# The early aggregate of a group norm's statistics moved up to cover the core's own four pieces, with fewer keep-awake products ahead of the group product

## What was changed

The early go covers the four own pieces alone (12 parts, half of the data), directly behind their statistics; the late go covers all eight others (10 parts). The copy of the reference mean moves from behind the fifth piece to behind the second. Four wide keep-awake products (behind the fifth to the eighth piece) stand ahead of the group product, not six, and between its halves stand two pairs of narrow ones, behind the statistics of the tenth and of the eleventh piece, in place of one pair behind the twelfth.

```diff
-AWAKE = range(PIECES - 7, PIECES - 1)
-
-EARLY = STATS_AT[-4]
-EARLY_SHARE = PIECE_AT[-4] / PIECE_AT[-1]
+AWAKE = range(PIECES - 7, PIECES - 3)
+
+EARLY = STATS_AT[NB]
+EARLY_SHARE = PIECE_AT[NB] / PIECE_AT[-1]
...
             over_groups(group_ps, shares[0], moments[0][:, :], start=True, stop=False)
-            pe.wait_ge(raw_done, STATS_AT[-1])
-            keep_awake(2, P)
+            for i in (PIECES - 2, PIECES - 1):
+                pe.wait_ge(raw_done, STATS_AT[i])
+                keep_awake(2, P)
             pe.wait_ge(moments_ready, 2)
...
-                if i == NB:
+                if i == 1:
                     dve.wait_ge(ref_summed, 1)
                     dve.tensor_copy(ref[:, :], ref_ps).then_inc(ref_kept, 1)
```

## The program it belongs to

```
x: (B=4, T=32, N=98, C=384) float32, G=32 groups of 12 channels, 12 heads of 32
g    = x.reshape(B, T, N, G, C // G)
norm = (g - mean(g, axis=(T, N, C // G))) / sqrt(var(g, same axes) + 1e-5)
qkv  = norm @ w_qkv.T                      # split into q, k, v
attn = softmax(causal_mask(q @ k.T * 32 ** -0.5))   # over T, for each n and head
out  = x + (attn @ v) @ w_proj.T + b_proj
```

## Where the time went without the edit

| | before |
|---|---|
| time, median of 3 runs | 129.12 us (128.8 to 129.12) |
| the profiled execution | 129.64 us, span of the slowest core 127.8 us |
| spans of cores 0 to 7 | 126.0, 125.1, 126.2, 127.1, 126.4, 127.8, 126.1, 127.4 us |
| granted TensorE clock | 0.999 to 1.000 on every core |
| busy share, slowest core (5) | PE 85%, VectorE 57%, GpSimd 47%, ScalarE 40% |
| chain that ended last, by engine | PE 82%, DMA 8%, VectorE 4% |
| first real product on core 5 | at 25.40 us, after 10.88 us in which ScalarE waited for `rstd` |
| the 12 instructions of the six wide keep-awake products | core 5: 15.62 to 22.93; core 3: 14.59 to 22.10; core 7: 15.89 to 22.11; core 0: 15.48 to 22.16 |

### Profiler output for the unedited kernel

One profiled execution on the slowest core, in us unless ns is written; L12 is line 12 of the kernel. 1 busy time (PEld: TensorE's weight loads), 2 busy tenths in 40 slices (PEclk: granted clock), 3 DMA queues, 4 the chain that ended last, 5 costly groups with the idle time before them and its releaser, 6 DMA issues.

```text
span 127.8 us, 3878 instructions; the slowest of 8 cores (125.1 to 127.8 us)
## 1 busy us (share of the span) xinstructions
PE 108.1 (85%) x1655; PEld 96.8 (76%) x1655; DVE 73.0 (57%) x164; ACT 51.4 (40%) x92; POOL 60.5 (47%) x63
## 2 busy tenths in 40 slices
PE   0010199999999997999999999999999999999990
PEld 0010145599988986999999899999898988997990
DVE  1086999388023739173738282828276869867242
ACT  4064300299566376336563526563431312122000
POOL 7459930310002777877374645454546455670000
PEclk9999999999999999999999999999999999999999
DMA  3999999900000000000000000000000031004053
GB/s 78 226 289 299 315 315 348 346 32 0 5 0 15 0 5 0 8 0 5 0 5 0 5 0 8 0 5 0 5 0 5 0 151 39 8 1 188 35 218 132
DMA packets 3377, 9.88 MB, mean 77 GB/s; under 512 B 512, under 2 KB 1440, under 8 KB 3360
## 3 DMA queue, kind: packets, MB, share of 16 engines
q1 hardware_dynamic: 3360, 9.64, 23.2%
HBM read 7.18 MB, written 2.41 MB: 75 GB/s over the span
## 4 chain that ended last, share of the span: by engine, by line
PE 82%; DMA 8%; DVE 4%; issue 1%; ACT 1%; SPq 1%; POOL 0%
PE acc L343 31%; PE acc L338 18%; PE acc L340 14%; DMA x_all<-in_x 8%; PE o_bank L374 7%; PE acc L383 6%; PE s_bank L356 6%; DVE raw L553 2%; SPq L277 1%; DVE pT_pair L515 1%; DVE x_all L528 1%; POOL rstd L682 0%; ACT oT_hi L454 0%; ACT x_all L429 0%; ACT w_hi L467 0%
## 5 line engine op out<-in xcount | busy, mean ns | idle before, releaser
L639 POOL TENSOR_TENSOR probs<-probs,peak 128x384 f32<-128x384 f32 (+1 forms) x13 | 10.8, 832 | 32.2 <-DVE peak L498 32.2
L646 POOL TENSOR_TENSOR p_pair<-probs,inv_pair 128x768 f32<-128x768 f32 (+1 forms) x13 | 19.3, 1482 | 8.3 <-DVE inv_pair L507 5.9
L496 DVE TENSOR_TENSOR probs<-s_bank,mask 128x384 f32<-128x384 f32 (+1 forms) x13 | 7.2, 556 | 23.6 <-PE s_bank L356 23.6
L343 PE MATMUL acc<-x_hi,w_hi 128*128 128x384 f32 (+2 forms) x72 | 17.2, 346 | 1.1 <-ACT x_all L429 0.8
L343 PE MATMUL acc<-x_hi,w_lo 128*128 128x384 f32 (+2 forms) x72 | 16.9, 342 | 0.0
L343 PE MATMUL acc<-x_lo,w_hi 128*128 128x384 f32 (+2 forms) x72 | 16.8, 341 | 0.0
L438 ACT ACTIVATE k_pair<-acc,k_bias,parity 128x384 f32<-128x384 f32 (+1 forms) x24 | 14.7, 673 | 4.7 <-PE acc L343 4.7
L553 DVE BATCH_NORM_STATS2 raw<-x_all 128x6 f32<-128x384 f32 (+5 forms) x22 | 12.0, 595 | 6.5 <-DMA x_all<-in_x 6.5
L383 PE MATMUL acc<-p_pair 128*128 128x384 f32 (+1 forms) x20 | 9.5, 625 | 6.8 <-DVE raw L553 6.8
L652 POOL TENSOR_TENSOR x_all<-x_all,v_bias 128x384 f32<-128x384 f32 (+1 forms) x13 | 13.2, 1015 | 3.0 <-ACT x_all L429 3.0
L343 PEld LDWEIGHTS acc<-x_hi,w_hi 128*128 128x128 f32 x72 | 12.9, 188 | 2.3 <-ACT x_all L429 1.1
(11 more groups left out here) (63 smaller groups left out, 178.5 us busy)
## 6 DMA issues: line engine op xcount, KB each, us to landing
w_raw<-in_w SPq DMA_DIRECT2D x4, 576.0 KB, 14.3
x_all<-in_x SPq DMA_DIRECT2D x3, 576.0 KB, 7.5
out<-x_all SPq DMA_DIRECT2D x3, 576.0 KB, 2.8
x_all<-in_x SPq DMA_DIRECT2D x2, 512.0 KB, 11.5
x_all<-in_x SPq DMA_DIRECT2D x1, 624.0 KB, 10.6
out<-x_all SPq DMA_DIRECT2D x3, 208.0 KB, 2.0
x_all<-in_x SPq DMA_DIRECT2D x2, 256.0 KB, 12.4
x_all<-in_x SPq DMA_DIRECT2D x1, 240.0 KB, 12.5
```

Source lines behind the costliest of these rows:

```text
L343: mm = pe.matmul(dst, ws[wi][:, KINDS.index(kind), k, e * P:(e + 1) * P], xs[xi][:, k, last - n:last], **flags)
L639: pool.tensor_tensor(p, p, peak[0:n, t % 2, :].unsqueeze(2).to_broadcast([n, H, T]), ALU.subtract).then_inc(shifted, 1)
L646: pool.tensor_tensor(p_pair[t % 2][0:n], probs[t % 2][0:n].unsqueeze(2).to_broadcast([n, H, PAIR, T]), inv_pair[0:n, t % 2].unsqueeze(3).t ...
```

## Measured

The edit cost 1.9% of the run time.

The changed kernel takes 131.91 us (median of 4 runs, 130.88 to 131.94) against 129.12 us before: ratio 1.019, 95% interval 1.015 to 1.023. It is slower, by 1.5 to 2.3%; the forecast was 128.5 us. Ratios are taken over the fast runs, each kernel against the kernel before as it ran beside it (129.12 us here, 129.69 beside the first four experiments, 129.81 beside the last), so they differ a little from quotients of the medians.

The account below looks back on a forecast made before the run. Statistics (loads, VectorE, group product) bound the kernel up to the first real product. VectorE and TensorE terms gave core 5 0.8 to 1.0 us, core 7 0.3; core 7 then ends last, -0.6 to -0.7: 128.5 us, range 128.0 to 129.2.

Parts of the forecast that it names:

- all before the first real product is won or lost once, whole: Statistics bound the kernel up to the first real product; TensorE is busy behind it, so gains ahead count once, whole.
- The VectorE term: Early go moved on VectorE, ahead of the first real product: net about -0.4 us on core 5, -0.3 on core 7.
- The TensorE term: Fewer wide products ahead of the group product: most of the 0.6 us of core 5's longer bank wait goes.
- The two halves: VectorE's early go and TensorE's keep-awake products, ahead of the first real product: together core 5 gains 0.8 to 1.0 us.
- The way to a slower kernel that was named: TensorE starts later, stays slow in the first real products on core 5: some 129.9 us; slower had chance 0.09.
- core 7 would set the end: Core 7 gains only 0.3 us, so it ends last, near 127.1 against 127.8: -0.6 to -0.7 us.

Follow-up runs that it names:

- the first four experiments: Changed kernel with one-input instructions (129.96 us), with GpSimd's splits held off (129.62 us), its keep-awake part alone (128.75 us), its early go alone (132.41 us).
- the last: Changed kernel with one-input instructions, plus each of the four wide keep-awake products waiting for one piece less: 129.35 us, ratio 0.999.

## Afterwards

### Why the prediction was wrong

A gain of 0.6 us was forecast, and the kernel became 1.9% slower. The main cause: the early aggregate was moved into the time in which GpSimd splits the own pieces (four `tensor_tensor` of 2.35 to 2.54 us each, back to back), and the small VectorE instructions behind it read two tensors from SBUF; such an instruction waits for the running GpSimd instruction to end. One such instruction, of one element a partition, took 2.42 us on the slowest core (14.60 to 17.02) in place of 0.16, and ended with GpSimd's split (17.00). With these instructions written as `tensor_scalar`, nothing else touched, they took 0.14 to 0.27 us beside the same GpSimd work and the time went from 1.019 of before to 1.001; with GpSimd's splits held off instead, the two-input ones took 0.15 to 0.22 us and the time was 0.999 of before. So about 2% hangs on this one stall.

The Trainium skill, "SBUF — State Buffer", section "Who interferes with whom", has the rule: "A DVE instruction with two SBUF inputs contends with a GpSimd instruction that reads SBUF", and one with at most one SBUF input outside the two-port modes does not. The traces agree: beside GpSimd's last split a `tensor_scalar` took 0.14 us, and a `tensor_tensor` up to 2.50.

The steps of the prediction, one by one:

- That all before the first real product is won or lost once, whole, was right for the mean: from the first real product to the end the eight cores took 101.99 us before and 101.98 changed. It does not hold for every kernel tried: that stretch was 101.39 us with the keep-awake part alone and 102.40 with one-input instructions and earlier keep-awake products, by a pause of TensorE that comes and goes with the time at which a packet of its program is loaded.
- The VectorE term, -0.4 us on core 5 and -0.3 on core 7, is the step that failed. It priced the early go at its new place by its rows at the old one (1.17 us), less what a shorter aggregate saves, and had no term for what GpSimd does beside it. The aggregate was sized rightly (0.48 us and 0.43 measured, as estimated), the instructions behind it were not: their 0.15 to 0.22 us held at 19.9 us, when GpSimd was idle, and not at 14.6, where they cost 1.65 to 2.5 us on seven cores and 0.62 and 2.32 on the eighth. From the start of the fourth piece to the late moments the cores took 1.23 us longer on average (10.05 to 11.28). Without the stall it is 9.80 with one-input instructions and 9.37 with GpSimd held off, so 0.25 to 0.68 us less than before: the rest of the term was about right. The evidence stood in the trace of before, in the timeline of an engine that the prediction does not mention. On core 5 the small instruction ran at 19.94 us, and GpSimd's splits from 7.71 to 17.19 (timelines of VectorE and then of GpSimd, kernel before, core 5):

```profile
19.94 0.16 DVE L564 TENSOR_TENSOR moments<-mv,ref 128x1 f32<-128x1 f32 x1
```

```profile
7.71 9.48 POOL L680 TENSOR_TENSOR x_lo<-x_all,x_hi 128x1152 fp32r<-128x1152 f32 x4 [2.73 <-ACT x_hi L461]
```

- The TensorE term said that most of the 0.6 us which VectorE waited too long for the bank on core 5 would go. It failed too. The start of the wide products was taken to move 0.9 us later. It moved 3.0 on average (15.2 to 18.2), as they wait for the fifth piece's statistics behind the stall; without the stall it would still be 1.3 later, 1.1 of it measured against the fourth piece's start. The eight instructions of four products took 4.8 us on average against 6.7 for twelve, so 1.9 were saved and not 2.4. The 2.4 took every instruction at core 5's mean of 0.61 us, but that mean mixes two paces, mostly 0.64 us from start to start up to 21.2 us and 0.32 from 21.8 on. The extra narrow pair cost 0.45 (1.14 against 0.69) as forecast. VectorE's wait for the bank rose from 0.68 to 0.92 us on average. With the early go moved and all six wide products kept, the wait was 1.78 us and the kernel took 132.41 us.
- The two halves were taken to add up. The keep-awake half alone takes 0.992 of before (128.75 us), and with the early go on top of it, even without a stall (one-input instructions), it is 1.001. Ahead of the first real product these two kernels are level (12.21 and 12.28 us from the fourth piece's start): the late moments come 0.29 us sooner, and VectorE waits 0.36 us longer for the bank, since at its new place the early go delays the fifth piece by 1.1 us, and TensorE's products wait for the statistics of that piece. The rest, 0.84 us (101.39 against 102.23), is the pause behind it, on none of the cores in the one and on five in the other.
- The way to a slower kernel that was named, a TensorE still slow in its first real products, did not happen. The chain of waits has the same length for the first 54 real products before (core 5) and changed (core 4):

```profile
25.40 9.96 PE acc L343 x54
```

```profile
26.57 9.96 PE acc L343 x54
```

- That core 7 would set the end was not borne out: in the four runs the slowest was core 4, 1, 2 and 7. The stall is about as long as what is left of GpSimd's split when VectorE arrives, and that differs from core to core and run to run. The mean core lost 1.5 us and the slowest 2.1, which fits, though no run sets that apart.

### What to carry to other kernels

Before a small instruction is moved to a "free" stretch of its engine, read the timeline of the other engines over that stretch too, above all GpSimd's against VectorE instructions with two SBUF inputs; here a one-element instruction cost up to 2.50 us beside a GpSimd instruction of 2.54. Where it has to stay there, give it one tensor input and per-partition scalars. And when work is moved ahead of a step that another engine waits for (here the statistics that release the keep-awake products), count the delay that is passed on, since it can eat much of the gain: here 0.16 of 0.25 us with the stall gone. And what a kernel wins or loses behind the place that was changed is to be read too, before a difference in time is put down to the change.

### What the runs showed of the hardware

- A VectorE instruction of 128x1 with two SBUF inputs took up to 2.50 us beside a GpSimd `tensor_tensor` of 2.35 to 2.54 us, whose own duration did not change. On one core VectorE arrived just before one GpSimd instruction ended and the next began: the two-input instruction that had waited (0.62 us) and the one right behind it (0.15) got through, and the third waited out the next GpSimd instruction (2.32).
- `bn_aggr` (0.48 us) and `tensor_scalar` with per-partition scalars (0.14 to 0.27 us) were not held up by it; `bn_stats` ran on beside the splits as well (three parts of 416 in 1.58 us).
- Wide keep-awake products went at two paces, one twice the other. On core 5 of the kernel before their instructions start 0.64 us apart from 18.03 to 21.23 us and 0.32 apart from 21.80 on, and the trace's record of the granted clock begins at 21.71, with 1.00. On core 7 the pace changes between 18.89 and 19.64, and the record begins at 19.09. Ahead of that the trace has no record, so the 1.00 that the views print there says nothing; the pace fits the lower of the two levels (1.2 against 2.4 GHz), which is a reading and not a measurement. TensorE ran wide products back to back up to the change. In the kernel before it also sorts the cores: the four on which the faster pace began by 19.4 us waited 0.47 to 0.48 us for the bank, the four on which it began at 20.7 us or later waited 0.55 to 1.28.
- A pause of TensorE of 0.3 to 1.15 us, 24 us behind its first real product, was there on none to all of the cores depending on the kernel, and moved the mean core's time by up to 1.0 us. On all 56 cores traced it goes with a 16 KB packet of instructions that is loaded 22.0 to 22.7 us behind the first real product and not 16.9 to 17.6. What makes that load late is open.
